# Mixing weights carried in the rows of x, the sort ahead of them on VectorE, and a reordered start of the routed passes

## What was changed

The weights are written into x's own DRAM rows, behind their 512 numbers, by one transfer in place of four, and the gather of x brings them (515 numbers a row) into a wider SBUF tile; `load_coef`, its wait for `sort_rows` and its four loads per group go. One count for all the sorted rows is awaited once, after the last `w1` load. On VectorE the sort and the table come before the normalised weights. On TensorE the gate products, `gate_top` and `order_row` come earlier among the dense passes, and the in-product of the first sorted pass precedes the last dense out-product. At the end SyncE loads layer 3's weight pieces and mixing matrices before it waits for the last bias addition, and the layer 3 bias comes last.

```diff
@@ -181,7 +181,8 @@
             return ctx.enter_context(nc.semaphore(name))
 
 
-        x = sb("x_rows", [P, TILES, D])
+        x_wide = sb("x_rows", [P, TILES, D + E2 + 1])
+        x, coef_sorted = x_wide[:, :, 0:D], x_wide[:, :, D:D + E2]
         l1w = (GROUPS - 2) * L1PIECE
         w2_rows = sb("w2_rows", [P, 4 * C * D + max(2 * C * D, 2 * l1w)], F32R)
         w2 = w2_rows[:, 0:E2 * 2 * C * D].rearrange("p (e h c d) -> p e h c d", e=E2, h=2, c=C)
@@ -800,26 +802,31 @@
             dve.tensor_scalar(top[:, 0], g3[:, 3], 2.0, None, ALU.is_equal)
             dve.tensor_scalar(top[:, 1], g3[:, 3], 1.0, None, ALU.is_equal)
             link(dve.tensor_scalar(g3[:, 6], g3[:, 3], 0.0, None, ALU.is_equal))
-            for at, begin, n in ((0, 0, GT * DENSE), (GT * DENSE, GT * SORTED, GT)):
-                a = dve.tensor_tensor(absent[:, :, at:at + n, :],
+            for at, begin, n in SEGMENTS:
+                a = dve.tensor_tensor(absent[:, at:at + n].rearrange("p n k e -> p k n e"),
                                       g3[:, 6, begin:begin + n, :].unsqueeze(1).to_broadcast([P, TB, n, E2]),
                                       token0_of.unsqueeze(2).unsqueeze(3).to_broadcast([P, TB, n, E2]), ALU.mult)
             a.then_inc(top_done, 1)
 
+        def top_shares(dve, link):
+
+            s0, s1, s2 = (g3[:, 2, :, e] for e in range(E2))
             dve.tensor_reduce(g1[:, 3], g3[:, 2], AX.X, ALU.max)
             dve.tensor_tensor(g1[:, 4], s0, s1, ALU.max)
             link(dve.tensor_tensor(g1[:, 5], s0, s1, ALU.min))
             link(dve.tensor_tensor(g1[:, 9], g1[:, 4], s2, ALU.min))
+
+        def norm_shares(dve, link):
+
             link(dve.tensor_tensor(g1[:, 12], g1[:, 5], g1[:, 9], ALU.max))
             link(dve.tensor_tensor(g1[:, 13], g1[:, 3], g1[:, 12], ALU.add))
             link(dve.tensor_scalar(g1[:, 14], g1[:, 13], 1e-8, None, ALU.add))
             link(dve.reciprocal(g1[:, 15], g1[:, 14]))
+
+        def gate_coef(dve, link):
+
             dve.tensor_tensor(g1[:, 0], g1[:, 3], g1[:, 15], ALU.mult)
             link(dve.tensor_tensor(g1[:, 1], g1[:, 12], g1[:, 15], ALU.mult))
-
-        def gate_coef(dve, link):
-
-            dve.wait_ge(top_mm, 1)
             ranked = ps[7][:, 0:2 * TILES * E2].rearrange("p (k t e) -> p k t e", k=2, t=TILES)
             dve.tensor_tensor(g3[:, 4], ranked[:, 0], wide(g1[:, 0]), ALU.mult)
             link(dve.tensor_tensor(g3[:, 5], ranked[:, 1], wide(g1[:, 1]), ALU.mult))
@@ -828,6 +835,7 @@
 
         def sort_batches(dve, link):
 
+            dve.wait_ge(top_mm, 1)
             without = ps[7][:, 2 * TILES * E2:ORDER_AT].rearrange("p (n e) -> p n e", e=E2)
             for e in range(E2):
                 link(dve.tensor_tensor_scan(cum[:, e, :], ones[:, 0:SLOTS], without[:, :, e],
@@ -995,22 +1003,14 @@
 
             for s in range(GT * TB):
                 tt, k = s // TB, s % TB
-                sp.dma_start(x[S * k:S * (k + 1), tile_of(g) + tt, :],
-                             x1_d[bass.ds(batches[s], 1)].rearrange("a r d -> (a r) d")).then_inc(xs_in[g], 16)
+                sp.dma_start(x_wide[S * k:S * (k + 1), tile_of(g) + tt, 0:D + E2],
+                             x1_d[bass.ds(batches[s], 1), :, 0:D + E2].rearrange("a r d -> (a r) d")).then_inc(xs_in[g], 16)
 
         def sort_rows(sp, g, batches):
 
             for s in range(GT * TB):
                 sp.dma_start(sorted3_d[GT * TB * g + s:GT * TB * g + s + 1], mixed3_d[bass.ds(batches[s], 1)])\
-                  .then_inc(rows_in[g], 16)
-
-        def load_coef(sp, g):
-
-            sp.wait_ge(rows_in[g], 16 * GT * TB)
-            src = sorted3_d[GT * TB * g:GT * TB * (g + 1), AGG:].rearrange("(t b) (r e) -> b r t e", t=GT, e=E2)
-            for k in range(TB):
-                sp.dma_start(coef_sorted[k * S:(k + 1) * S, tile_of(g):tile_of(g) + GT, :], src[k])\
-                  .then_inc(coef_in[g], 16)
+                  .then_inc(sorted3_out, 16)
 
         def route_sync(sp):
 
@@ -1025,10 +1025,6 @@
                 load_piece(sp, n, par, piece)
             sp.dma_start(sorted3_d[SLOTS:B, 0:AGG], mixed3_d[TB * GT * DENSE:TB * GT * SORTED, 0:AGG])\
               .then_inc(sorted3_out, 16)
-            sp.wait_ge(coef_done, 1)
-            dst = mixed3_d[:, AGG:].rearrange("(t b) (r e) -> b r t e", b=TB, e=E2)
-            for k in range(TB):
-                sp.dma_start(dst[k], coef[k * S:(k + 1) * S, :, :]).then_inc(coef_out, 16)
             for tt in range(GT):
                 sp.wait_ge(c2_out[tt], 16 * SORTED)
             sp.wait_ge(gate_mm, 2 * GROUPS)
@@ -1037,12 +1033,15 @@
                 batches = batch_values(slot_of(q, 0))
                 gather_cond(sp, q, batches)
                 if q == 1:
+                    sp.wait_ge(coef_done, 1)
+                    sp.dma_start(x1_d[:, :, D:D + E2].rearrange("(t b) r e -> (b r) t e", b=TB), coef[:, :, :])\
+                      .then_inc(coef_out, 16)
                     sp.wait_ge(table_done, 1)
                     sp.wait_ge(w1_out, 16 * (GROUPS - 2))
                     for p in (E2, E2 + 1):
                         load_w1(sp, p)
                     sp.wait_ge(x1_out, 16 * SORTED)
-                    sp.wait_ge(coef_out, 16 * TB)
+                    sp.wait_ge(coef_out, 16)
                 elif q < UNITS:
                     load_w1(sp, first_pass(q))
                 g = q - 1
@@ -1053,20 +1052,20 @@
                     if q > 1 and last_pass(q) > first_pass(q):
                         load_w1(sp, last_pass(q))
                     sort_rows(sp, g, batches)
-                    load_coef(sp, g)
             load_w1(sp, PASSES - 2)
             load_w1(sp, PASSES - 1)
-            sp.wait_ge(sorted3_out, 16)
+            sp.wait_ge(sorted3_out, 16 * (SLOTS + 1))
             sp.dma_start(rowbias_d[3].rearrange("(b o) -> b o", o=S), sorted3_d[:, S * S:AGG]).then_inc(rows3_out, 16)
-            sp.wait_ge(bias_new, E2 * GT * GROUPS)
-            sp.dma_start(bias[:, 0, :], t["bias3"].to_broadcast([P, D])).then_inc(bias_in, 16)
             for k in (6, 7):
                 n, par, _, piece = fixed_piece(k)
                 load_piece(sp, n, par, piece)
+            for v in range(2):
+                load_mix(sp, Group(3, 0, v))
             sp.wait_ge(rows3_out, 16)
             for v in range(2):
-                load_mix(sp, Group(3, 0, v))
                 load_rowbias(sp, Group(3, 0, v))
+            sp.wait_ge(bias_new, E2 * GT * GROUPS)
+            sp.dma_start(bias[:, 0, :], t["bias3"].to_broadcast([P, D])).then_inc(bias_in, 16)
 
         def prefetch(sp, G):
 
@@ -1503,31 +1502,31 @@
                     expert_in(pe, 0, (2,))
                     l1_adapt(pe, last, 1)
                     cond2(pe, GT * SORTED)
-                    for tt in range(GT):
-                        gate(pe, GT * DENSE + tt)
+                    gate(pe, GT * DENSE)
+                    cond2(pe, GT * SORTED + 1)
                     expert_in(pe, 0, (3,))
-                    cond2(pe, GT * SORTED + 1)
-                    expert_in(pe, 1, (0, 1))
-                    for tt in range(GT):
-                        gate(pe, GT * SORTED + tt)
-                    expert_in(pe, 1, (2, 3))
+                    for n in range(GT * DENSE + 1, 2 * GROUPS):
+                        gate(pe, n)
+                    expert_in(pe, 1)
+                    gate_top(pe)
                     expert_out(pe, 0, None, (0,))
-                    gate_top(pe)
+                    expert_in(pe, 2, (0,))
+                    order_row(pe)
                     expert_out(pe, 0, None, (1,))
-                    expert_in(pe, 2)
-                    order_row(pe)
-                    expert_out(pe, 1, None)
-                    expert_out(pe, 2, None)
+                    expert_in(pe, 2, (1, 2, 3))
+                    expert_out(pe, 1, None, (0,))
+                    expert_out(pe, 1, None, (1,))
                     pe.wait_ge(table_done, 1)
                     experts = nc.values_load_multi_w_load_instructions(
                         table[0:1, E_AT:F_AT], engines=[mybir.EngineType.PE], min_val=0, max_val=E2 - 1)[1]
-                    for p in range(E2, PASSES):
+                    expert_in(pe, E2)
+                    expert_out(pe, 2, None)
+                    for p in range(E2 + 1, PASSES):
                         expert_in(pe, p)
-                        if p > E2:
-                            if p == PASSES - 1:
-                                for tt in range(GT):
-                                    cond(pe, V0, tt)
-                            expert_out(pe, p - 1, experts[expert_at(p - 1) - E_AT])
+                        if p == PASSES - 1:
+                            for tt in range(GT):
+                                cond(pe, V0, tt)
+                        expert_out(pe, p - 1, experts[expert_at(p - 1) - E_AT])
                     expert_out(pe, PASSES - 1, experts[expert_at(PASSES - 1) - E_AT])
 
```

(50 more changed lines are left out.)

## The program it belongs to

```python
router_input = concat([h, mean_abs(text rows) / mean_abs(vision rows)])   # per batch
scores = softmax(router_input @ gate_w + gate_b)          # 3 experts
top_val, top_idx = top_k(scores, 2); top_val /= sum(top_val) + 1e-8
out[e] = act_e(h @ w1[e] + b1[e]) @ w2[e] + b2[e]         # tanh, gelu, silu
moe = sum over i of top_val[..., i] * out[top_idx[:, 0, i]]   # the batch's first row picks the experts
# layer 3: mix the rows of each batch by its own matrix, then  x @ (weight * scale).T + bias
```

## Where the time went without the edit

| | |
|---|---|
| median of three runs | 576.59 us |
| the profiled execution | 576.89 us |
| its span in the trace | 575.0 us |
| mean granted TensorE clock | 0.941 of full speed |
| TensorE busy (matmul) | 502.8 us, 87% |
| VectorE, ScalarE, GpSimd busy | 264.7, 210.0, 216.6 us |
| DMA | 92.09 MB, mean 160 GB/s |
| the chain that ended last: PE, SP's DMA queue, DMA | 51%, 21%, 12% of the span |

### Profiler output for the unedited kernel

The page is one execution under the profiler, slowest core; times in us unless marked ns, Lnnn a source line. Parts: engine busy times, 40 slices in busy tenths (PEclk is TensorE's granted clock), DMA queues, the critical chain, the costliest instruction groups (busy, mean ns, idle before and its releaser), DMA issues.

```text
span 575.0 us, 10004 instructions
## 1 busy us (share of the span) xinstructions
PE 502.8 (87%) x3122; PEld 453.7 (79%) x3122; DVE 264.7 (46%) x653; ACT 210.0 (37%) x380; POOL 216.6 (38%) x165
## 2 busy tenths in 40 slices
PE   9789999999999989969498959798982876899992
PEld 7579888999999989859397859687871765788871
DVE  3876564776777663830223243334334122443321
ACT  2631222433332212603536253635453631732210
POOL 3274756443343331311314222232223130456670
PEclk9999999999999988998699979898987879899997
DMA  8977643255665516173829191928437604013323
GB/s 294 263 260 252 182 162 105 76 166 185 198 198 197 193 29 183 25 262 119 288 97 331 48 326 44 331 71 299 131 93 232 280 1 109 18 35 72 70 72 106
DMA packets 57747, 92.09 MB, mean 160 GB/s; under 512 B 19712, under 2 KB 40832, under 8 KB 55624
## 3 DMA queue, kind: packets, MB, share of 16 engines
q1 hardware_dynamic: 56528, 88.04, 48.1%
q10 hardware_dynamic: 1168, 3.42, 1.8%
HBM read 72.76 MB, written 18.97 MB: 160 GB/s over the span
## 4 chain that ended last, share of the span: by engine, by line
PE 51%; SPq 21%; DMA 12%; issue 8%; ACT 3%; DVE 2%; ACTq 1%; POOL 0%; DVEq 0%; POOLq 0%
PE bank L408 14%; PE bank L420 10%; DMA sorted_scratch<-mixed_scratch 7%; PE bank L526 6%; SPq L1004 5%; SPq L991 5%; PE bank L377 5%; SPq L998 4%; PE bank L370 4%; SPq L943 3%; PE bank L544 3%; PE bank L464 3%; PE bank L474 2%; DMA mix_kernels<-in_kern 2%; PE bank L435 2%
## 5 line engine op out<-in xcount | busy, mean ns | idle before, releaser
L526 PE MATMUL bank<-cond_lo,w_rows 128*128 128x256 f32 x304 | 93.4, 310 | 43.7 <-DMA w_rows<-w_scratch 37.4
L526 PE MATMUL bank<-cond_hi,w_rows 128*128 128x256 f32 x608 | 123.1, 304 | 1.7 <-DVE x_rows L713 1.7
L1795 POOL TENSOR_TENSOR act_lo<-act_f,act_hi 128x512 fp32r<-128x512 f32 x38 | 52.1, 1371 | 163.7 <-ACT act_hi L632 163.7
L526 PEld LDWEIGHTS bank<-cond_hi,w_rows 128*128 128x128 f32 x608 | 106.2, 215 | 2.1 <-issue 1.8
L526 PEld LDWEIGHTS bank<-cond_lo,w_rows 128*128 128x128 f32 x304 | 64.6, 214 | 47.8 <-issue 47.5
L544 PE MATMUL bank<-w_rows,act_hi 128*128 (+1 forms) x304 | 96.2, 397 | 2.6 <-issue 2.0
L880 POOL TENSOR_TENSOR cond_lo<-cond_f,cond_hi 128x512 fp32r<-128x512 f32 x48 | 72.0, 1500 | 63.9 <-ACT cond_hi L552 56.5
L726 DVE SCALAR_TENSOR_TENSOR x_rows<-bank,coef_pass,x_rows 128x512 f32<-128x512 f32 (+1 forms) x32 | 24.0, 751 | 146.0 <-PE bank L544 143.4
L892 POOL TENSOR_TENSOR x_rows<-x_rows,ffn_bias 128x512 f32<-128x512 f32 (+1 forms) x48 | 63.1, 1316 | 63.4 <-DVE act_f L756 55.7
L620 ACT ACTIVATE act_f<-bank,small 128x256 f32 (+1 forms) x148 | 60.5, 471 | 70.5 <-PE bank L526 69.2
L544 PEld LDWEIGHTS bank<-w_rows,act_hi 128*128 128x128 f32 x304 | 55.8, 188 | 15.5 <-issue 3.4
(11 more groups left out here) (188 smaller groups left out, 685.9 us busy)
## 6 DMA issues: line engine op xcount, KB each, us to landing
w_rows<-w_scratch SPq DMA_DIRECT2D x16, 2048.0 KB, 9.2
windows<-in_windows SPq DMA_DIRECT2D x12, 512.0 KB, 6.1
stage<-in_w SPq DMA_DIRECT2D x12, 512.0 KB, 4.6
w_scratch<-w_rows SPq DMA_DIRECT2D x6, 1024.0 KB, 5.5
cond_f<-c_scratch SPq DMA_DIRECT2D x72, 64.0 KB, 1.9
x_rows<-in_x SPq DMA_DIRECT2D x8, 512.0 KB, 7.3
x_scratch<-x_rows SPq DMA_DIRECT2D x7, 512.0 KB, 6.1
c_scratch<-cond_rows SPq DMA_DIRECT2D x14, 256.0 KB, 3.8
```

The costliest lines, as they stand in the source:

```text
L526: mm = pe.matmul(pre_bank(p, k)[:, (f % 2) * GR:(f % 2 + 1) * GR], (w1h, w1l)[a][:, p % E2, c, f * P:(f + 1) * P], (ch, cl)[w][q % 2][:, c ...
L1795: pool.tensor_tensor(al[p % 2][:, 2 * k:2 * k + 2, :], af[:, 2 * k:2 * k + 2, :], ah[p % 2][:, 2 * k:2 * k + 2, :].bitcast(F32), ALU.subtr ...
```

## A guess before measuring

The DMA queue's issuing order was taken to bound layer 2's routed passes. Savings of 18, 6, 4 and 6 us, 34 in total, take 577 to 543 us, 541 with a higher clock; 8 times in 10 between 530 and 554.

## Measured

The kernel now needs 6.7% less time.

The changed kernel takes 537.48 us, the median of four runs (536.43 to 539.13), against 577.05 us before: the ratio is 0.9328, with a 95% interval of 0.9276 to 0.938. On another chip it took 533.24 us against 579.36 us, a ratio of 0.9245 (0.9199 to 0.9292). The profiled execution took 537.85 us, its span is 536.0 us.

A forecast was written before the change was run, and what follows sets the result against it.

The forecast's parts named there:

- The queue sets the unit's period, and TensorE takes over once it is freed: Layer 2's routed passes: issuing engine sheds 8.4 us a unit, to about 19.4 us, so TensorE's 24 us becomes the bound.
- 18 us in the routed units, 6 us at the extra passes: Layer 2: 3 us of TensorE idling back in each of six routed units, 6 us in the extra passes' unit.
- The clock: Whole kernel: less idling may also lift the granted clock, taking the forecast from 543 to 541 us.
- 4 us from the sort ahead of the weights and TensorE's new order: Start of layer 2's routed passes: gathers start about 6 us sooner, first weight load must still land; 4 us counted.
- 6 us at the step to layer 3, since its loads no longer wait for the last bias: Step to layer 3: TensorE's 6.2 us wait for x_mix behind the last bias is nearly all saved; 6 us.
- The rival, that DMA throughput binds the weight loads (584 us): Routed passes: DMA throughput binds weight loads; wider gathers and 12-byte store cost more; 584 us, slower by over 1%: 0.02.

## Review

### Why the prediction was right

Main cause: SyncE issues its transfers in order, and in each unit of two routed passes its program stood still until eight row copies had landed, only to load the mixing weights behind them. These waits came to 39.2 us in seven units, and held back the weight loads that TensorE needed. With the weights' new transport alone in the kernel before, which takes away the wait and the four small loads behind it, the time fell from 577.7 to 544.4 us. With that wait alone put back into the changed kernel, adding no transfer, it took 555.9 us instead of 537.5 (533.2 on another chip). With the four loads put back and nobody waiting for them it took 531.7 us: neither their issue nor their packets cost time as long as the queue has slack. With the wait there is no slack, and then they count too: of the 23.2 us that the ten routed passes from the third on gained, the wait alone brings back 13.5, and a unit of the queue is another 1.8 us longer in the kernel before, where issuing the four loads took 1.75 us.

The Trainium skill, page "DMA: Bandwidth & Descriptors", section "Two DMAs through the same engine are not ordered", says that a transfer depending on an earlier one has to be issued after a wait for the earlier one's completion semaphore. The kernel before has that wait in each unit; the trace shows SyncE standing in it for up to 6.6 us, and it went because the dependent transfer went.

Point by point:

- **The queue sets the unit's period, and TensorE takes over once it is freed.** Right. A unit took about 27.8 us before. The forecast was 19.4 us for the queue (27.8 less 6.6 of waiting and 1.75 of issuing) and 24 us for TensorE; measured are 20.1 and 22.7 us, and TensorE then has no gap in ten passes.
- **18 us in the routed units, 6 us at the extra passes.** The units were mis-sized. Counted were 3 us of idle time in each of six units, 15 us of it in the five units of the ten passes. These gave 23.2 us: 16.3 us of idle time, close to the count, and 6.9 us of busy time that the sum took as fixed (24 us a unit, really 22.7). The extra passes gave 6.6 us: the 10.7 us wait for a late weight load became one of 5.8 us, and 1.7 us are busy time.
- **The clock.** The forecast kept 2 us for a higher granted clock and named it as a maybe. This was the term most underrated: 6.9 us in the ten passes and more outside them. Of the waits for weights ahead of and between those passes, all but the shortest are followed by slow matmuls. In the 4 us from the end of the waits of 7.8, 6.0, 3.2 and 2.6 us the granted clock was 0.50, 0.51, 0.57 and 0.57; behind the wait of 1.65 us it was 1.00. Three windows of the kernel before, around the wait of 7.8 us that ends at 284.65 us, show it (the clock is the third value from the end):

```profile
278.00:284.60 6.60, 0.00 (x0) 0.00 (x0) 0.99 (x2) 6.22 (x10) 1.73 (x3) 0.56 1.04 370
284.60:288.00 3.40, 3.35 (x16) 3.38 (x17) 0.00 (x0) 0.00 (x0) 1.19 (x1) 0.50 0.95 346
288.00:292.00 4.00, 4.00 (x32) 4.00 (x32) 0.00 (x0) 2.09 (x5) 0.00 (x0) 0.87 0.53 206
```

  After 6.6 us without a matmul the clock is at 0.50, that is 1.2 GHz, and 16 matmuls are done in 3.4 us; in the next 4 us it is back towards 2.4 GHz, and 32 are done. The Trainium skill, page "TensorE: Matmul & The Clock Gate", section "Part 1: The HAM clock gate (the "warmup" mystery)", has the same two levels, the lower one for an idle array; this trace agrees, with 0.50 of full speed behind the wait.
- **4 us from the sort ahead of the weights and TensorE's new order.** The size came out near by luck: the stretch from layer 2's first in-product to the third routed pass is 6.1 us shorter, but not for this reason. With the old order put back in the changed kernel it grew by 1.5 us only (72.5 against 71.1). With the new transport alone in the kernel before it fell from 77.2 to 69.8 us: the gain is the wait of 7.8 us ahead of the third routed pass, which went with SyncE's wait for the first row copies and so belongs to the term of the units. The gathers did start sooner, as forecast, 31.0 us after layer 2's first in-product where it had been 37.2. But the first routed pass needs a 2 MB weight load as well, and the last dense out-product, which stood ahead of it, now stands behind it: TensorE waits 6.7 us there, where it had waited 2.6. The store of the weights right ahead of that load may have a share in it, by the rows 2.5 us; no run moved it alone. Sooner gathers thus gave 1.5 us and not 4.
- **6 us at the step to layer 3, since its loads no longer wait for the last bias.** The mechanism was right, the size too small: with the old order of the loads put back, the stretch up to layer 3 took 43.8 us instead of 34.7, so the order is worth 9.1 us: 6.7 us idle, and 2.3 us of slower matmuls behind it.
- **The rival, that DMA throughput binds the weight loads (584 us).** It did not come. The DMA share of the ten passes rose from 0.58 to 0.70, and a 2 MB load landed in 8.7 us instead of 9.2. One piece of it shows: the 12-byte store just named, ahead of the first weight load.
- **What was not foreseen.** The same program took 6.1 us more ahead of layer 2 in one profiled execution than in another, most of it at a lower granted clock in the first 60 us. In the first profiled execution this hid 6.2 of the 45.2 us saved from layer 2 on. So the forecast of 541 us was close to 537.5 us partly by luck, because a term it lacked went against those it had too small; the profiled execution without it took 532.4 us, the median of the six beside it 533.2 us.

One part stays open. From layer 2 on the kernel with the unawaited loads was 3.0 us faster than the changed kernel, and its in-products took 5.64 us against 5.76. The extra tile moves the tiles behind it; whether that is the reason was not tried.

### What to carry to other kernels

When one queue issues everything in order, look in its timeline for a hole between issues and ask which later transfer really depends on what is waited for; small data can travel with a transfer that is made anyway. While such a hole sets the period, everything issued behind it costs too; once the queue has slack, four such loads a unit cost nothing here. A wait of TensorE can cost its length and then some more at the low clock: here 6.9 us on 16.3 us. Starting a chain sooner is worth little by itself (1.5 us here for gathers that start 6 us sooner): ask what the first product waits for last, and what independent work stands in front of that wait.

### What the runs showed of the hardware

The granted clock in the first 60 us differed between executions of one kernel: 0.83, 0.87 and 0.87 in three windows of 20 us in one, and 1.00, 0.83 and 1.00 in another. Layer 2 started at 213.7 us in the first and at 207.6 us in the second; about 2 of the 6.1 us are waits, the rest goes with the clock. Over the eight profiled executions of all kernels it started between 207.1 and 216.5 us. The six later runs of the same program, on another chip, lie at 532.4 to 533.3 us and at 537.2 to 537.6 us. Small differences between kernels are better read from a start inside the program than from the whole span: from layer 2 on the two profiled executions differ by 0.6 us.

TensorE's granted clock over the 4 us behind a wait for weights was 0.50 to 0.57 where the wait had taken 2.6 to 7.8 us, and 1.00 behind one of 1.65 us, in the kernel before. The length of the wait alone does not decide it: behind 1.71 us of idle time ahead of layer 2 the clock was 0.50 in the kernel before, and behind 1.66 us at the same place it was 1.00 in the changed kernel. A store of 24 KB in 12-byte pieces took 5.2 us to land, and in the 3.9 us from the issue of the 2 MB load behind it the DMA engines were busy 0.90 of the time at 97 GB/s.
